# Inverse norms of the q and k heads: a power instruction on POOL in place of a logarithm and an exponential on ACT

**Profile.** One profiled execution on the slowest core, in us unless ns is written; L12 is line 12 of the kernel. 1 busy time (PEld: TensorE's weight loads), 2 busy tenths in 40 slices (PEclk: granted clock), 3 DMA queues, 4 the chain that ended last, 5 costly groups with the idle time before them and its releaser, 6 DMA issues. The chain is left out here.

```text
span 318.2 us, 10552 instructions; the slowest of 8 cores (309.1 to 318.2 us)
## 1 busy us (share of the span) xinstructions
PE 262.8 (83%) x4348; PEld 193.2 (61%) x4348; DVE 195.1 (61%) x386; ACT 196.7 (62%) x405; POOL 148.3 (47%) x156
## 2 busy tenths in 40 slices
PE   2766448999899998399999599989999899998764
PEld 0554124577567766277776476868677776666552
DVE  0288338395775857265947548849687595775223
ACT  2361244667759669059678378597876859568253
POOL 0000738757366474246574653655936547353000
PEclk9995555899999999879999979999999999999955
DMA  4359722201702008602009601044010521003000
GB/s 109 94 116 308 250 46 85 55 2 31 173 2 52 4 4 197 205 2 52 2 7 219 181 11 46 0 115 159 21 37 0 162 112 37 18 2 69 4 0 16
DMA packets 9311, 23.94 MB, mean 75 GB/s; under 512 B 2160, under 2 KB 4400, under 8 KB 8496
## 3 DMA queue, kind: packets, MB, share of 16 engines
q1 hardware_dynamic: 9264, 23.26, 26.8%
HBM read 17.47 MB, written 0.13 MB: 55 GB/s over the span
## 5 line engine op out<-in xcount | busy, mean ns | idle before, releaser
L912 POOL TENSOR_TENSOR qk<-qk 128x512 f32<-128x512 f32 x48 | 61.4, 1278 | 35.0 <-DVE qk L1346 35.0
L1346 DVE TENSOR_TENSOR qk<-psum,tab 128x1024 f32<-128x1024 f32 x48 | 58.5, 1219 | 5.7 <-ACT sqr L1192 5.2
L925 POOL TENSOR_TENSOR qk<-qk,rn 128x512 f32<-128x512 f32 x48 | 49.0, 1042 | 11.0 <-ACT rn L1203 9.6
L905 POOL TENSOR_TENSOR wl<-wraw,wh 128x512 fp32r<-128x512 f32 x20 | 25.6, 1281 | 25.6 <-ACT wh L1177 25.6
L123 ACT ACT_TABLE_LOAD x27 | 34.6, 1283 | 2.3 <-PEq L104 1.2
L1249 ACT COPY oT<-psum 128x512 f32<-128x512 f32 x24 | 14.1, 587 | 31.5 <-PE psum L982 31.0
L1192 ACT ACTIVATE sqr<-psum 128x512 f32<-128x512 f32 x48 | 28.5, 593 | 5.9 <-PE psum L959 5.8
L1353 DVE TENSOR_REDUCE ss<-sqr 128x8 f32<-128x512 f32 x48 | 31.4, 675 | 0.0
L971 PE MATMUL psum<-wv,xs 128*64 128x512 f32 x96 | 27.8, 657 | 1.8 <-DVE qk L1346 1.2
L982 PE MATMUL psum<-ident,qk 128*128 128x128 f32 x192 | 28.4, 288 | 0.6
L1042 PE MATMUL psum<-v_even,pT 64*32 64x65 f32 x768 | 20.9, 224 | 9.2 <-issue 7.6
(11 more groups left out here) (168 smaller groups left out, 528.5 us busy)
## 6 DMA issues: line engine op xcount, KB each, us to landing
wraw<-in_w_qk SPq DMA_DIRECT2D x6, 1024.0 KB, 9.6
v_even<-v_odd SPq DMA_DIRECT2D x36, 130.0 KB, 2.4
wv<-in_w_v SPq DMA_DIRECT2D x6, 512.0 KB, 5.6
wo<-in_w_o SPq DMA_DIRECT2D x6, 512.0 KB, 6.9
w<-in_w SPq DMA_DIRECT2D x6, 341.0 KB, 8.3
w<-in_w SPq DMA_DIRECT2D x6, 192.0 KB, 8.4
v_even<-v_odd SPq DMA_DIRECT2D x12, 65.0 KB, 2.1
win<-in_w_in_t SPq DMA_DIRECT2D x1, 321.0 KB, 4.3
```

The costliest lines, as they stand in the source:

```text
L905: nc.gpsimd.tensor_tensor(wl[:, layer % 2, qk_columns(k)], wraw[:, layer % 2, qk_columns(k)], wh[:, layer % 2, qk_columns(k)].bitcast(F32) ...
L912: nc.gpsimd.tensor_tensor(c, c, s[:, :, ::-1, :], ALU.add).then_inc(rope_added[k], 1)
L925: nc.gpsimd.tensor_tensor(h, h, w, ALU.mult).then_inc(qk_done[k], 1)
L1346: nc.vector.tensor_tensor(qk[:, k, :, :].rearrange("p w (h d) -> p w h d", d=DH), src, table, ALU.mult).then_inc(roped[k], 1)
```

**Timings so far.**

| | before |
|---|---|
| time, median of three runs | 318.48 us (316.91 to 318.6) |
| time of the profiled execution | 319.96 us |
| its span, slowest core | 318.2 us (cores: 309.1 to 318.2 us) |
| TensorE matmul busy | 262.8 us (83%) |
| ACT busy | 196.7 us (62%) |
| DVE busy | 195.1 us (61%) |
| POOL busy | 148.3 us (47%) |
| ACT table loads | 27, 1.283 us each |

**Task.**

```python
def l2norm(t):
    return t / jnp.maximum(jnp.linalg.norm(t, axis=-1, keepdims=True), 1e-12)
...
q = l2norm(q) * qs
k = l2norm(k) * ksc
...
q = q * cos * scale + rotate_half(q) * sin * scale
k = k * cos * inv + rotate_half(k) * sin * inv
out = local_attention(q, k, v)
```

**Patch.** ACT's logarithm and exponential over 128 partitions x 16 sums are removed, with their semaphore. POOL raises the floored sums to the power -0.5 instead, element by element against a tile that holds -0.5, behind its maximum and a wait on that maximum. No table load is removed.

```diff
+    minus_half = sb(ctx, "minus_half", [P, HEADS])
...
-    rn_steps = sems("rn_steps", 2)
+    rn_done = sems("rn_done", 2)
...
+        nc.gpsimd.memset(minus_half[:, :], -0.5).then_inc(half_set, 1)
+        pool.wait_ge(half_set, 1)
...
-        def floor_sums(n, g):
+        def inverse_norms(n, g):
             r = slice(16 * g, 16 * g + 16)
             pool.wait_ge(summed[2 * g], n + 1)
             pool.wait_ge(summed[2 * g + 1], n + 1)
+            if n:
+                pool.wait_ge(qk_done[2 * g], n)
+                pool.wait_ge(qk_done[2 * g + 1], n)
             nc.gpsimd.tensor_scalar(ss[:, r], ss[:, r], 1e-24, None, ALU.max).then_inc(floored[g], 1)
+            pool.wait_ge(floored[g], n + 1)
+            nc.gpsimd.tensor_tensor(rn[:, r], ss[:, r], minus_half[:, :], ALU.pow).then_inc(rn_done[g], 1)
 
         def rope_norm(n, k):
-            pool.wait_ge(rn_steps[k // 2], 2 * n + 2)
+            pool.wait_ge(rn_done[k // 2], n + 1)
             pool.wait_ge(rope_added[k], n + 1)
...
             if live(n - 1):
-                floor_sums(n - 1, 1)
+                inverse_norms(n - 1, 1)
                 rope_add(n - 1, 2)
                 rope_norm(n - 1, 2)
                 rope_norm(n - 1, 3)
...
                 rope_add(n, 0)
                 rope_add(n, 1)
-                floor_sums(n, 0)
+                inverse_norms(n, 0)
                 rope_norm(n, 1)
                 rope_norm(n, 0)
                 rope_add(n, 3)
...
-        def inverse_norms(n, g):
-            r = slice(16 * g, 16 * g + 16)
-            act.wait_ge(floored[g], n + 1)
-            if n:
-                act.wait_ge(qk_done[2 * g], n)
-                act.wait_ge(qk_done[2 * g + 1], n)
-            nc.scalar.activation(rn[:, r], ss[:, r], ACT.Ln).then_inc(rn_steps[g], 1)
-            act.wait_ge(rn_steps[g], 2 * n + 1)
-            nc.scalar.activation(rn[:, r], rn[:, r], ACT.Exp, scale=-0.5).then_inc(rn_steps[g], 1)
...
                 norm_root(n - 2)
-            if live(n - 1):
-                inverse_norms(n - 1, 1)
-            if live(n - 2):
                 gelu_table(n - 2)
...
             if live(n):
-                inverse_norms(n, 0)
                 squares(n, 2)
                 evac_v(n, 1)
...
-                dve.wait_ge(rn_steps[k // 2], 2 * n)
+                dve.wait_ge(rn_done[k // 2], n)
```

More of the change, by code:

```diff
@@ L783, in build_layers @@
     zeroed = sem(ctx, "zeroed")
+    half_set = sem(ctx, "half_set")
     mask_ready = sem(ctx, "mask_ready")
```

**After the run.** Run time went up by 17.9%.

The changed kernel takes 373.22 us, median of four runs (372.99 to 375.02), against 317.7 us before in the same comparison: 1.1786 times as long, with a 95% interval of 1.1682 to 1.1891, or 55.5 us more.

The account below looks back on a forecast made before the run. The prediction took the kernel as a round of dependent steps over five engines; minus 3.5 us from ACT's relief and plus 3.5 us from the power summed to about zero: 318 us, 8 times in 10 between 311 and 333 us.

Parts of the forecast that it names:

- The power's price: Length of POOL's new power instruction: in no row, guessed at 0.9 us, with a same-shape maximum's 0.24 us as floor.
- A power of up to 0.96 us is free in the second half: POOL, second half of the heads: an addition stands between and POOL still waited 0.96 us, so that length costs nothing.
- Late per first half by the products' lateness, less a quarter for slack: POOL's first-half products: 0.4 us late, times twelve bodies, less a quarter for slack, is plus 3.5 us.
- Minus 3.5 us from ACT: ACT ahead of the gelu: 0.35 us of the removed steps reaches the gelu in ten bodies, minus 3.5 us.
- The slow side: Power of 2 us, 1.5 us late per first half at TensorE's transposes: plus 18 less 3.5, 333 us; slower: 0.42.

**Why the prediction was wrong.**

The prediction was 318 us, between 311 and 333; the changed kernel takes 373.22 us, 55.5 us more than before. The main cause is the length of the power instruction on POOL: 2.932 us each, 24 times, in a chain of POOL instructions that sets the pace of every body: from the maximum of the first half of the heads to the last product of the second half it took 106.1 us before and 158.9 us after, over twelve bodies. With a product of the same operands in its place, which takes 0.223 us, the kernel took 320.28 us, so 52.9 of the 55.5 us are the power's length.

- **The power's price was the step that failed.** I guessed 0.9 us, with the maximum's 0.24 us as a floor, and said that no row had it. It is 2.932 us, over three times the guess and twelve times the floor. The maximum of the same shape was a floor so low that it said nothing of the power: at one shape the function made 0.223 us or 2.932 us. With this price alone put into my sum, it would have given some 337 us (3.09 us between the maximum's end and the product in place of 0.58, twelve times, less a quarter, less 3.5), so a second step failed too.
- **"A power of up to 0.96 us is free in the second half" was wrong.** I read a wait of 0.96 us from one body that was not typical: in most bodies POOL's product followed the addition with no wait, since ACT worked while POOL added. On POOL the power stands in line ahead of that addition and delays it whole. With the power in the second half alone the kernel took 352.99 us, the larger share of the loss, in the half that I had priced at nothing.
- **"Late per first half by the products' lateness, less a quarter for slack" had the slack and the way wrong.** At the true price this step gives 30 us, or 23 us less the quarter, and with the power in the first half alone the kernel took 27.0 us more than before. That these are near is luck. In the kernel before, TensorE started the first half's transposes 1.0 to 1.6 us behind POOL's products on average, so far more than a quarter of the 2.5 us was slack. What the step left out made up for it: on POOL, a power in the first half also holds back the second half's maximum. POOL's chain grew by 16.4 us, not by twelve whole powers, as that maximum had been waiting for DVE for part of it. Another 6.9 us lie outside the chain.
- **"Minus 3.5 us from ACT" did not come.** The steps ahead of the gelu did go, and TensorE's wait for the gelu's product fell from 5.4 to 1.0 us. But with the product in place of the power, where POOL's new instruction is nearly free and that wait is 2.0 us, the kernel is 2.6 us slower than before. TensorE's transposes waited instead for the softmax exponential on ACT (7.2 us against 3.2) and for POOL's product (4.2 us, no row before). Which of the two makes the 2.6 us stays open.
- **The slow side was named, and too small.** I gave a power of 2 us and 333 us as the strongest way to the slower side, with the first half's transposes alone. The direction and the place are right; a length of 2.93 us and the second half are what carried it past the range.

TensorE's clock looked like a second cause and is next to none in the full change. Half-speed stretches (1.2 in place of 2.4 GHz) grew from 18 to 54 us, mostly behind waits for POOL. When these waits were filled with spare matmuls, they fell to 16 us and the kernel took 372.51 us, the same within 1 us. With the power in the first half alone, the same filling of the first half's waits took the kernel from 344.66 to 335.78 us in one run, and what lies outside POOL's chain from 133.9 us back to 126.9; how that divides between the clock and TensorE's stalls was not separated further.

On TensorE's clock the Trainium skill's page "TensorE: Matmul & The Clock Gate" (section "What's actually happening") says that it has two states, 2.4 GHz when busy and 1.2 GHz when not. The traces agree: the granted clock goes between 1.00 and 0.50, and eight transposes take 1.04 or 2.12 us. On POOL the Trainium skill's page "GPSIMD Engine Reference" (section "2.1 Instruction dispatch") describes an elementwise instruction as a loop in software rather than fixed hardware. The rows fit that, without showing the loop itself: 223 ns for a product and 2932 ns for a power of the same 128x16 values.

**What to carry to other kernels.**

Before a transcendental is moved to POOL, measure that one instruction at its real shape: another operation of the same shape told next to nothing of it here. On an engine that works in order, price the move along that engine's whole chain, from the wait that starts it to the last result that others need; adding the lateness at one consumer missed the second half here, which cost 35.3 us alone, and came near in the first half only by luck. And whether an engine's slower clock behind a wait costs anything depends on which engine sets the pace; here filling the waits gave nothing where POOL did (373.22 and 372.51 us). Fill the wait and see, with less than the wait holds.

**What the runs showed of the hardware that was not expected.**

A float power on POOL over 128x16 values takes 2.928 to 2.935 us in 24 instances, against 0.222 to 0.224 us for a product and 0.25 us for a maximum with a constant. ACT's logarithm and exponential of the same values took 0.22 and 0.21 us. In the changed kernel TensorE's clock fell to half behind a wait of only 0.51 us, after TensorE had been busy for 21.0 of 24 us (half speed from about 284.6 to 288 us), and stayed up through waits of 1.11 and 0.35 us later in that body.
